# Layer 1 experts: tokens sorted on the chip into 15 blocks of 256, run between the groups of local attention

## What was changed

Each token goes only through its own expert. From the logits, place() computes on the chip every token's slot in a list sorted by expert, each expert padded to a multiple of 256; 15 blocks hold any split. Token numbers are scattered to that list in DRAM. For each block indirect DMAs gather the 256 normalized rows (stored by layer 0 to xn1), which two transposing DMAs turn, and the expert's gate, up and down weights, of which eight casting DMAs in layer 0 have made a bf16 copy in DRAM (wbf). A block is cut into six parts: gate, up, and four down products of 128 tokens by 512 features. The 90 parts are issued between the 48 groups of local attention. The silu is built from tanh, its factor 0.5 folded into the hidden product; results are stored sorted (ys), and 16 indirect DMAs bring them to G in token order after the last block. The order of projections is now Q, K, V; the norms of Q and K run three steps behind instead of two, the barrier ahead of local attention is replaced by waits, and two memsets go to GpSimd. emit_moe is removed.

```diff
 XW = ND * T + 128
+TE = 256
+NE = T // TE + 7
+NSUB = 2 * NE
+WROW = 8 * 512 + 2 * 1024
...
+    kb.dtmp("xn1", (T, D), BF16)
+    kb.dtmp("wbf", (1024, WROW), BF16)
+    kb.dtmp("slots", (NSUB * 128, 1), U32)
+    kb.dtmp("ys", (NE * TE, D), BF16)
     kb.dout("out", (T, D))
...
+        t_rows[i] = dma("sync", f"s_xn1{i % 4}", lambda e: e.dma_start(
+            out=xn1v[i], in_=g0[:, i * D:(i + 1) * D]))
+
+    kb.t_wbf = []
...
+    def cast_expert(e_):
+
+        kb.t_wbf.append(dma("gpsimd", f"s_wbf{e_ % 2}", lambda e: e.dma_start(
+            out=H["wbf"][e_ * 128:(e_ + 1) * 128, :],
+            in_=H["l1_we"][e_ * 128:(e_ + 1) * 128, :])))
 
...
             kb.t_gw = dma("gpsimd", "s_gw", lambda e: e.dma_start(
                 out=sb["gw"][:], in_=H["l1_gw"][:, :]))
...
+def emit_route(kb, F):
...
+    t = do("gpsimd", lambda e: e.iota(sb["tid"][:], pattern=[[128, 16]], base=0,
+                                      channel_multiplier=1))
+    need("sync", kb.t_l1i)
+    slotv = bass.AP(H["slots"].tensor, 0, [[NSUB, 128], [1, NSUB]])
+    t_zero = dma("sync", "s_slots", lambda e: e.dma_start(out=slotv, in_=sb["idx"][:]))
...
+    t_lg = v = do("vector", lambda e: e.tensor_tensor(
+        ge3, lg3, gmax[:].unsqueeze(2).broadcast_to([128, 16, 8]), ALU.is_ge))
...
+    def seq(*fs):
...
+        for f in fs:
+            v = do("vector", f)
+            need("vector", v)
+        return v
...
+    def place():
+
+        need("tensor", t_oh, kb.t_l1i)
+        do("tensor", lambda e: e.matmul(PS[:, 3072:3200], sb["cmask"][:], oh[:],
                                         start=True, stop=True))
...
+        t = do("tensor", lambda e: e.matmul(PS[:, 3200:3328], sb["ones128"][:], oh[:],
+                                            start=True, stop=True))
+        need("vector", t, t_oh)
+        e3 = [128, 8, 16]
+        v = seq(
+            lambda e: e.tensor_copy(csum[:], PS[:, 3200:3328]),
+            lambda e: e.tensor_tensor_scan(gin[:], csum[:], csum[:], 0.0,
+                                           ALU.add, ALU.bypass),
+            lambda e: e.tensor_reduce(n8[:], csum[:].rearrange("p (e i) -> p e i", i=16),
+                                      AX.X, ALU.add),
...
+        kb.t_placed = v
+        v = seq(
+            lambda e: e.tensor_tensor(gin[:], gin[:], oh[:], ALU.mult),
+            lambda e: e.tensor_reduce(pos[:], bass.AP(gin, 0, [[128, 128], [1, 16], [16, 8]]),
+                                      AX.X, ALU.add),
+            lambda e: e.tensor_copy(sb["posi"][:], pos[:]),
...
+            lambda e: e.tensor_copy(sb["widx"][:], ej[:]))
+        need("gpsimd", t_loc, t_tid, t_zero)
+        t_sc = []
+        for i in range(NT):
+            t_sc.append(dma("gpsimd", f"s_sc{i % 4}", lambda e, _i=i: e.indirect_dma_start(
+                out=H["slots"][:, :],
+                out_offset=bass.IndirectOffsetOnAxis(ap=sb["loci"][:, _i:_i + 1], axis=0),
+                in_=sb["tid"][:, _i:_i + 1].bitcast(U32), in_offset=None)))
+        need("sync", *t_sc[-4:])
+        kb.t_idx = dma("sync", "s_slots", lambda e: e.dma_start(
+            out=sb["idx"][:], in_=slotv))
...
+    sqr = [kb.S(f"sqr{i}", (128, 1024), BF16) for i in range(3)]
+    cosf, sinf = G[:, 10240:12288], G[:, 12288:14336]
+    rt = G[:, 14336:15360]
+    wv = A3[:, 0:8192]
...
         st["n"] += 1
-        b = n % 2
+        b, b3 = n % 2, n % 3
+        if n == 2:
+            place()
...
         def norm():
-            need("tensor", st["sq"][b], st["nrm"])
+            need("tensor", st["sq"][b3], st["nrm"], t_lg)
+            if n == 0:
+                need("tensor", kb.t_placed)
...
+        if len(norms) == 3:
+            norms.pop(0)()
+        if turns:
+            turns.pop(0)()
+        turns.append(turn)
+        norms.append(norm)
...
-    settle_late()
-
+    for oc in range(8, 16):
+        project(oc, lambda o: X[:, o:o + 512], RK, 16, True)
...
+    def gather_weights(j):
+
+        need("gpsimd", kb.t_widx, *kb.t_wbf, t_dn.get((j - 2, 3)))
+        t_we[j] = dma("gpsimd", f"s_we{j % 2}", lambda e: e.indirect_dma_start(
+            out=wb[j % 2], out_offset=None, in_=H["wbf"][:, :],
+            in_offset=bass.IndirectOffsetOnAxis(ap=sb["widx"][:, j:j + 1], axis=0)))
+
+    def gather_rows(j):
+
+        need("gpsimd", kb.t_idx, *t_xs.get(j - 1, ()))
+        t_row[j] = [dma("gpsimd", f"s_row{s}", lambda e, _s=s: e.indirect_dma_start(
+            out=xrow[_s], out_offset=None, in_=H["xn1"][:, :],
+            in_offset=bass.IndirectOffsetOnAxis(
+                ap=sb["idx"][:, 2 * j + _s:2 * j + _s + 1], axis=0))) for s in two]
+
+    def turn_rows(j):
+
+        need("sync", *t_row[j], t_gu.get((j - 1, 1)))
+        t_xs[j] = []
+        for s in two:
+            dst = bass.AP(G, 12288 + s * 128, [[NT * D, 128], [TE, ND], [1, 128]])
+            src = xrow[s].rearrange("p (c q) -> p c q", q=128)
+            t_xs[j].append(dma("sync", f"s_xs{s}", lambda e, _s=src, _d=dst:
+                               e.dma_start_transpose(_d, _s)))
+
+    settle = [turns.pop(0)] + [norms.pop(0) for _ in range(3)]
     t_one = do("vector", lambda e: e.memset(
         bass.AP(RV, 64, [[NT * 1040, 128], [65, NT * 16], [1, 1]]), 1.0))
     t_v = {}
+    need("gpsimd", t_kmm[0])
+    gather_rows(0)
+    gather_weights(0)
     need("tensor", *t_wv, kb.t_bias1)
     for i in range(NT):
         b = i % 2
...
-
-
-    need("vector", t_v[15], t_v[14])
-    st["z"] = [t_v[14], t_v[15]]
-    for oc in range(8, 16):
-        project(oc, lambda o: X[:, o:o + 512], RK, 16, True)
-    settle_late()
-    t_b1 = bound(0, sb["negb1"])
-
-
-    kb.barrier()
-    kb.free_to(mark2)
-    wmask = X[:, 15360:15360 + 864]
+        if settle:
+            settle.pop(0)()
+        if i == 5:
+            t_b1 = bound(0, sb["negb1"])
+            need("sync", st["rt"])
+            turn_rows(0)
+            need("gpsimd", st["rt"])
+            gather_rows(1)
+            gather_weights(1)
+    t_vmm = t
+
+    kb.free_to(mark)
+    wmask = X[:, 15360:15360 + 144]
     pw = [kb.S(f"pw{i}", (128, 6 * 256), BF16) for i in range(3)]
     rw = [kb.S(f"rw{i}", (128, 6), F32) for i in two]
+    th = [kb.S(f"th{i}", (128, 512), F32) for i in two]
+    need("sync", t_vmm)
     t_wm = dma("sync", "s_wmask", lambda e: e.dma_start(
         out=wmask, in_=H["c_wmask"][:, :]))
 
+    def expert(j, k):
...
+        W, b7 = wb[j % 2], k % 2
+        base = 3072 + 512 * b7
+        if k < 2:
+            need("tensor", t_we[j], *t_xs[j], t_b6.get("d") if k == 0 else t_b7.get("d"))
+            for f in two:
+                for dc in range(8):
+                    g = (lambda e, _f=f, _d=dc: e.matmul(
+                        PS[:, base + _f * 256:base + (_f + 1) * 256],
+                        W[:, _d * 512 + (2 * k + _f) * 128:
+                          _d * 512 + (2 * k + _f + 1) * 128],
+                        xs[:, _d * TE:(_d + 1) * TE], start=(_d == 0), stop=(_d == 7)))
+                    t = do("tensor", g) if (f, dc) == (1, 7) else kb.op("tensor", g)
+            t_gu[j, k] = t
+            if k == 0:
+                need("scalar", t, t_int.get(j - 1))
+                t_rl[j] = t_b6["g"] = do("scalar", lambda e: e.activation(
+                    rl, PS[:, base:base + 512], AF.Relu, bias=0.0, scale=1.0))
+                return
+            need("vector", t, t_rl[j], t_dn.get((j - 1, 3)))
+            v = t_b7["g"] = do("vector", lambda e: e.scalar_tensor_tensor(
+                out=inter, in0=PS[:, base:base + 512], scalar=0.5, in1=rl,
+                op0=ALU.mult, op1=ALU.mult))
+            need("vector", v)
+            t_int[j] = do("vector", lambda e: e.tensor_tensor(inter, inter, rl, ALU.mult))
+            if j + 1 < NE:
+                turn_rows(j + 1)
+            return
+        sub, s = divmod(k - 2, 2)
+        prev = (t_b6 if b7 == 0 else t_b7)
+        need("tensor", t_int[j], prev["d"] if k > 3 else prev["g"])
+        for c in two:
+            t = do("tensor", lambda e, _c=c: e.matmul(
+                PS[:, base:base + 512],
+                inter[:, _c * TE + sub * 128:_c * TE + (sub + 1) * 128],
+                W[:, 4096 + _c * 1024 + s * 512:4096 + _c * 1024 + (s + 1) * 512],
+                start=(_c == 0), stop=(_c == 1)))
+        t_dn[j, k - 2] = t
+        need("scalar", t, t_th.get(s))
+        a = do("scalar", lambda e: e.activation(
+            th[s][:], PS[:, base:base + 512], AF.Tanh, bias=0.0, scale=1.0))
+        need("vector", a, t_ot.get(sub))
+        t_th[s] = prev["d"] = do("vector", lambda e: e.scalar_tensor_tensor(
+            out=ot[sub][:, s * 512:(s + 1) * 512], in0=th[s][:], scalar=1.0,
+            in1=PS[:, base:base + 512], op0=ALU.add, op1=ALU.mult))
+        if s == 1:
+            need("sync", t_th[0], t_th[1])
+            r0 = j * TE + sub * 128
+            t_ot[sub] = dma("sync", f"s_ys{sub}", lambda e: e.dma_start(
+                out=H["ys"][r0:r0 + 128, :], in_=ot[sub]))
```

(210 more changed lines are left out.)

86 lines of the change are left out of this document (41 added, 45 removed).

## The computation

```python
def _layernorm(x, axis=-1, eps=1e-5): ...
x = L0_attn_x                                        # (8, 2048, 1024), one batch row a core
xn = _layernorm(x)                                   # layer 0
x = x + _L0_attn_ref(xn, ...) * _silu(_L0_ffn_ref(xn, ...))
xn = _layernorm(x)                                   # layer 1
s = _L1_attn_ref(xn, ...)     # q, k, v; rope; 16-wide local attention -> A;
                              # causal attention over A with qa, ka; out @ Wd.T + bd
# _L1_ffn_ref, E = 8 experts, H = 1024, D = 256:
logits = jnp.einsum('th,eh->te', xf, gate_w)
expert_idx = jnp.argmax(logits, axis=-1)
onehot = jax.nn.one_hot(expert_idx, gate_w.shape[0], dtype=x.dtype)
g = jnp.einsum('th,ehd->etd', xf, wg)
u = jnp.einsum('th,ehd->etd', xf, wu)
inter = jnp.square(jax.nn.relu(g)) * u
inter = inter * onehot.T[:, :, None]
out = jnp.einsum('etd,edh->th', inter, wd)
x = x + s * _silu(out)
```

## Where the time went without the edit

| what | value |
|---|---|
| time before | 2279.49 us, median of 3 runs (2278.96 to 2279.76) |
| the profiled execution: span of its slowest core | 2276.4 us (cores 2271.8 to 2276.4) |
| TensorE busy in it | 1619.9 us, 71% |
| VectorE busy | 1362.1 us, 60% |
| ScalarE busy | 1247.6 us, 55% |
| GpSimd busy | 173.9 us, 8% |
| DMA | 113.25 MB, mean 50 GB/s |
| mean granted TensorE clock, both dies | 0.859 of full speed |

### One profiled run, no edit

How to read it: one execution, slowest core, us unless ns; L and a number is a source line. 1 busy time by engine, 2 the same in 40 slices (tenths; PEclk the granted TensorE clock), 3 DMA queues, 4 the chain that set the end, 5 groups by cost and what they waited for, 6 DMA issues and landing times.

```text
span 2276.4 us, 23370 instructions; the slowest of 8 cores (2271.8 to 2276.4 us)
## 1 busy us (share of the span) xinstructions
PE 1619.9 (71%) x7314; PEld 649.8 (29%) x7445; DVE 1362.1 (60%) x1789; ACT 1247.6 (55%) x1441; POOL 173.9 (8%) x244
## 2 busy tenths in 40 slices
PE   0066456666765665669999997797387888886786
PEld 0022122222221221234444443233263323331222
DVE  8788589999988888654332016326574344342654
ACT  1474178889878887631111123123253777878783
POOL 1000032323100000000000000000031000000000
PEclk9988777777777777779999999899657999998998
DMA  7453221110131211364541021001021000002223
GB/s 167 106 115 57 41 37 27 16 28 14 28 65 37 53 42 33 91 162 75 93 74 28 1 47 24 5 10 24 9 55 32 13 10 15 15 5 47 75 93 121
DMA packets 103697, 113.25 MB, mean 50 GB/s; under 512 B 80148, under 2 KB 80564, under 8 KB 101496
## 3 DMA queue, kind: packets, MB, share of 16 engines
q1 hardware_dynamic: 91192, 71.05, 12.3%
q0 software_dynamic: 12384, 40.69, 11.0%
HBM read 115.96 MB, written 16.81 MB: 58 GB/s over the span
## 4 chain that ended last, share of the span: by engine, by line
PE 43%; DVE 22%; ACT 18%; issue 13%; DMA 1%; DVEq 0%; ACTq 0%; SPq 0%; POOL 0%; POOLq 0%
PE PS L1384 10%; PE PS L1437 5%; PE PS L1806 3%; PE PS L1938 3%; DVE cs L929 3%; PE PS L1900 3%; PE PS L1614 3%; PE PS L793 2%; PE PS L824 2%; PE PS L1036 2%; ACT pt L1913 2%; DVE rt L1530 2%; ACT wgu L1913 2%; PE PS L970 2%; ACT sqr L1541 1%
## 5 line engine op out<-in xcount | busy, mean ns | idle before, releaser
L1384 PE MATMUL PS<-xn_fm,wgu 128*128 128x512 bf16 x1003 | 221.6, 381 | 1.3 <-issue 0.2
L959 PE MATMUL PS<-sq,bones 128*128 128x512 bf16 x254 | 93.0, 504 | 122.5 <-ACT sq L942 122.3
L793 PE MATMUL PS<-xn_fm,wz 128*128 128x512 bf16 x499 | 127.0, 407 | 29.2 <-SPq L111 26.3
L929 DVE TENSOR_TENSOR_SCAN cs<-vr,carr 128x1024 bf16<-128x1024 bf16 x64 | 147.6, 2339 | 0.0
L929 DVE TENSOR_TENSOR_SCAN cs<-vr 128x1024 bf16<-128x1024 bf16 x64 | 143.7, 2279 | 0.0
L1913 ACT ACTIVATE wgu<-PS,negb 128x1024 bf16<-128x1024 f32 (+2 forms) x128 | 122.3, 985 | 38.9 <-PE PS L1900 38.8
L1394 ACT ACTIVATE rl<-PS 128x1024 bf16<-128x1024 f32 x32 | 32.7, 1023 | 199.5 <-PE PS L1384 199.5
L1913 ACT ACTIVATE pt<-PS,negb 128x1024 bf16<-128x1024 f32 (+2 forms) x128 | 121.3, 977 | 35.5 <-PE PS L1900 35.5
L1806 PE MATMUL PS<-RQ,wgu 128*128 128x512 bf16 x500 | 128.8, 401 | 9.4 <-DVE RV L1781 8.4
L1384 PEld LDWEIGHTS PS<-xn_fm,wgu 128*128 128x128 bf16 x1024 | 100.6, 98 | 122.0 <-issue 2.5
L942 ACT ACTIVATE sq<-cs 128x1024 bf16<-128x1024 bf16 x128 | 127.7, 1045 | 5.9 <-DVE cs L929 4.9
(11 more groups left out here) (304 smaller groups left out, 3209.3 us busy)
## 6 DMA issues: line engine op xcount, KB each, us to landing
wz<-l_wz POOLq DMA_DIRECT2D x32, 384.0 KB, 4.8
xt<-x SPq DMA_DIRECT2D x8, 1024.0 KB, 6.3
wgu<-l_wgu POOLq DMA_DIRECT2D x8, 1024.0 KB, 11.8
wgu<-l_wproj POOLq DMA_DIRECT2D x32, 256.0 KB, 3.6
RQ<-x SPq DMA_DIRECT2D x16, 512.0 KB, 4.7
out<-RQ SPq DMA_DIRECT2D x16, 512.0 KB, 3.1
xres<-x SPq DMA_DIRECT2D x10, 512.0 KB, 6.0
x<-sgt SPq DMA_DIRECT2D x10, 512.0 KB, 2.6
```

The source lines that it names most:

```text
L793: f = (lambda e, _s=s, _d=dc: e.matmul(P[:, _s * 512:(_s + 1) * 512], wz[:, _d * 128:(_d + 1) * 128], xn_fm[:, _d * T + h * W + _s * 512: ...
L929: t_vrfree[r] = t_scan[s] = do("vector", lambda e: e.tensor_tensor_scan(cs[r][k][:], vr[r][:], vr[r][:], init, ALU.add, ALU.bypass))
L959: t = do("tensor", lambda e, _s=s2, _r=r: e.matmul(PM[:, _s * 512:(_s + 1) * 512], bones[:], sq[_r][k][:, _s * 512:(_s + 1) * 512], start= ...
L1384: g = (lambda e, _w=w, _f=f, _d=dc, _b=bb, _t=tt: e.matmul(PS[:, _b + _f * 512:_b + (_f + 1) * 512], _w[:, _d * 512 + _f * 128:_d * 512 + ...
```

## A guess before measuring

It expected DMA to bound the stage of blocks and local attention. Terms of 438 us replace 734, less 3 for row stores: about 293 us saved, so 1985 us, range 1930 to 2050.

## On the chip

Run time went down by 8.4%.

The changed kernel takes 0.916 of the time before, 95% interval 0.913 to 0.918: its profiled execution took 2081.63 us, against 2279.62 before. (The plain median of its four runs, 2123.89 us, holds two in which one die ran at a lower granted clock; the ratio leaves them out.) That is faster as forecast, but outside the range of 1930 to 2050. The spans of the eight cores are 2055.7 to 2080.1 us; core 7, the slowest, is shown.

The account below looks back on a forecast made before the run.

Parts of the forecast that it names:

- the blocks' stage: Blocks with local attention, after V: DMA-bound, 13 x 12.4 = 161 plus about 25 us for existing transposes, about 190 against 88.
- the sum: Barrier after layer 0 to global attention: 10 + 147 + 15 + 71 + 5 + 190 = 438 us in place of 734.
- The wait for logits and first weights: Start of the stretch after layer 0's barrier: logits and waiting for first weights, about 10 us.
- Q and K by themselves: Q and K projections: 32 halves at 4.6 us each if the deeper norm pipeline hides ScalarE and VectorE, 147 us.
- The stall of routing: Before further weight loads: serial small vector operations and 16 scatters, about 15 us of stall.
- the gathers that bring the results back to token order: Global attention: the G gathers are hidden, so that part stays unchanged.
- V: V projection, before local attention: stays at 71 us.
- the prologue: Prologue of local attention, after V: takes 5 us.
- the row stores in layer 0: Layer 0: the extra row stores cost 3 us, taken off the saving.
- the head: Start of the stretch after layer 0's barrier: logits and first weights, about 10 us.
- The rival that feared slow gathers: Block stage: gathers so slow that each block costs 33 us or more, stage about 500, kernel 2295; slower given 0.03.

## Afterwards

### Why the prediction was right in direction and too fast by some 100 us

The main cause of the gain: a token goes through one expert in place of eight, and TensorE's busy time falls by 236 us. The dense experts held TensorE for 341.6 us ahead of everything else in layer 1; they and local attention, 429.5 us in all, became one stage of 243.5. The kernel as measured took 2081.6 us in its profiled execution, ratio 0.916.

The step that failed: the forecast took the blocks' stage for the longest of its resources, DMA work of about 190 us, behind which the engines' work (VectorE some 120 us, little TensorE) would hide. The DMA work came out at that size, 192 us of DMA time in the first 231 us of the stage, though partly by luck: the forecast had 254 GB/s for all of it, and the software queue moved 295 GB/s and the hardware queue 186. VectorE was busy 112 us; TensorE, which the forecast called small and gave no number, 154 us. But the stage took 243.5 us, because the engines and the transfers do not hide behind one another:

- With weight and row transfers taken away, the stretch from the first to the last gate or up matmul still took 160 us on every core, with no engine above 78% busy; in the changed kernel it takes 222 us. The floor of 160 is close to the dependent chain of 15 blocks: gate and up, relu, two products, four down products with tanh and its product, through two PSUM banks (TensorE's result buffers) and one hidden tile. With the blocks put behind local attention, a block ran alone in 10.00 us, 15 blocks in 151 us, though its matmuls fill only about 5.9 of the 10. That this chain also sets the 160 between the groups is argued from these two numbers and from the trace, where two thirds of the work that ended last there are steps of a block and a fifth steps of attention; no run gave a block more banks or a second hidden tile. Local attention, 80 us alone, mostly hides: between the blocks it adds 9 us (160 less 151). So the interleaving works; it saves about 60 us against the order one after the other.
- Transfers come on top. Putting back the weights alone gave 188 us, the rows alone 191, both 222: 28, 31 and 62 us over the floor. No single one is the limit. Since engines take their instructions in order, a gate that waits for rows also holds up the attention groups behind it, so a late transfer is time lost and not time filled: in the changed kernel TensorE stands still 26 to 42 us a core ahead of gates that wait for transposed rows. Part of the 62 us can be TensorE's clock: on core 0 the same matmuls kept it busy 143 us at a granted clock of 0.85, and 127 us at 0.97 without the transfers. No run separates the two.
- That the one pair of buffers for gathered rows was the cause, as the chain of waits suggested, is ruled out: with a second pair that stretch was 224 to 252 us. On cores 0 to 3 it was longest (243 to 252); on the slowest of them the gates waited 63 us for transposed rows, against 38 in the changed kernel. Why transposes landed so late there is open. The tile for the transposed rows stayed single, and whether a second one would help was not measured.
- From the last gate or up matmul to global attention another 19 us pass (the last down products, the last transposes of local attention, waits); the sum had no term for this.

The other terms. The wait for logits and first weights was put at 10 us and took 17: the first projection waited 13.7 us for the last of the small constants, which landed 14.8 us after its issue, while 2 MB of V weights were being loaded. Q and K by themselves were right: 32 halves at a pitch of 4.52 us are 145 us, against 147 forecast, where Q and K took 198 before; the deeper norm pipeline does hide ScalarE and VectorE. The stall of routing was put at 15 us and took 28; the gathers that bring the results back to token order were called hidden and cost about 20. Both are bursts of 16 indirect DMAs, some 1.3 us each on the GpSimd queue, with weight loads behind them. With the same DMAs spread between the weight loads the kernel took 2057 to 2064 us, against 2082 to 2093, some 27 less: projections to V 152 to 156 us in place of 164 to 173, global attention to the end 546 to 552 in place of 556 to 568. V was 74 for 71, the prologue 10 for 5, and the row stores in layer 0 cost nothing (the barrier ends at 994.4 us, 994.9 before).

On core 7 the sum closes: +7 for the head, -2 and +13 for Q, K and routing, +3 for V, +5 for the prologue, +53 for the stage, +20 in global attention and -3 in layer 0 are 96 us over the forecast of 1985, so 2081.

The rival that feared slow gathers did not come: the weight gather of 1.57 MB landed in about 9.2 us, at 295 GB/s for the software queue, not the 163 that it had shown before, with casting loads.

The forecast passed over the price of the new activation mix. It is small: between 1269 and 1512 us there is a single table load of 1.28 us, at the first tanh, although 60 tanh and 62 exponentials alternate there. The Trainium skill, page "ScalarE: Activation LUTs", section "Table sets: the hidden batching unit", says that exp and tanh lie in one set; the trace agrees.

### What to carry to other kernels

Where small blocks replace one large product, size the stage by the dependent chain of one block (here 10.0 us for 5.9 us of matmul) times the number of blocks, and add transfers unless a run shows that they hide; the longest of the resources is only a lower bound. Work put into the gaps of such a chain can be nearly free (80 us of attention for 9, part of which may be the higher clock), but the chain itself is then a floor of its own. Whether deeper buffers would shorten it was not tried here. On a queue that works in order, a burst of many small indirect DMAs is a stall for every load behind it: spread them.

### What the runs showed of the hardware

- An indirect DMA of 128 rows occupies GpSimd for 0.94 to 0.97 us (medians), whether a row has 4 bytes, 2 KB or 12 KB; in a burst 0.27 to 0.30 us pass to the next.
- The granted clock of local attention changed with what stood between its groups: 0.50 of full speed before, the lower of the two levels (1.2 and 2.4 GHz); 0.98 in the same groups with blocks between and no transfers to wait for, the upper level nearly throughout; 0.79 in the changed kernel's stage. Where the blocks were put behind it, local attention alone ran 80 us at 0.50 again, TensorE busy 65 of them; part of what the interleaving saves may be this doubled clock, which no run separates.
- During both bursts cores of one die show stalls that the profile puts down to "remote", another core or an unknown queue: cores 5 to 7 in the scatters, 4 to 7 in the returning gathers. On core 7 VectorE waited 20.0 us in the first and 16.4 us in the second; cores 0 to 3 show no such stall at those places. What they wait for is open; with the bursts spread the stretches became nearly alike on all cores (151.6 to 155.7 and 546.3 to 551.7 us).
